# Batch-norm statistics of a graph network: 25 pieces after the first node loop, or two pieces per chunk inside it

## The diff under test

The 25 pieces of 500 nodes go. `take_statistics(c)` takes two pieces of 448 nodes of chunk c (the last piece has 404, without the padding). It is called inside the first node loop, behind the sums of chunk c + 1; the last two chunks are taken behind the loop. `stats` grows from 25 x 6 to 28 x 6 values per partition.

```diff
-BN_PARTS = 25
-BN_LEN = N // BN_PARTS
+
+BN_LAST = CW - (NPAD - N)
...
-        stats = sb("stats", [F, BN_PARTS * 6])
+        stats = sb("stats", [F, 2 * NC * 6])
...
-                if kind in AHEAD:
+                def take_statistics(c, last=False):
+
+                    v.wait_ge(hT_ready, c + (done + HT_EXTRA[k] + 1))
+                    v.sem_inc(v_go, 1)
+                    for b in range(2):
+                        n = BN_LAST if last and b else CW
+                        ins = nc.vector.bn_stats(stats[:, bass.ds(c * 12 + b * 6, 6)], big[0:F, bass.ds(c * (C * P) + b * CW, n)])
+                    if last:
+                        step.up(ins)
+
+                if kind == "gin":
+                    take_sums(0, 0, 0)
+                    with v.Fori(0, CTURNS - 1) as i:
+                        step.enter(i, 0)
+                        take_sums(i * 2 + 1, 1, i)
+                        take_statistics(i * 2)
+                        take_sums(i * 2 + 2, 0, i + 1)
+                        take_statistics(i * 2 + 1)
+                        step.leave(CTURNS - 1)
+                    take_sums(NC - 1, 1, CTURNS - 1)
+                    take_statistics(NC - 2)
+                    take_statistics(NC - 1, last=True)
+                elif kind in AHEAD:
...
-                            take_sums(c, h, i, free=kind != "gin")
-                            if kind != "gin":
-                                finish(c, h)
+                            take_sums(c, h, i, free=True)
+                            finish(c, h)
...
-                v.wait_ge(hT_ready, NC * (TURNED.index(k) + 1) + HT_EXTRA[k])
-                for s in range(BN_PARTS):
-                    ins = nc.vector.bn_stats(stats[:, s * 6:(s + 1) * 6], big[0:F, s * BN_LEN:(s + 1) * BN_LEN])
-                step.up(ins)
                 settle()
                 step.up(nc.vector.bn_aggr(bn[:, 0:2], stats[:]))
```

More of the change, by code:

```diff
@@ L48 @@
 assert U % 2 == 0
-assert BN_PARTS * BN_LEN == N and BN_LEN <= 512
+assert 0 < BN_LAST <= CW <= 512
 assert NC * C == J and NC % 2 == 0 and G % S == 0 and S % 2 == 0 and G1 % 2 == 0 and G1 * U1 == T and PAD_NODE >= N
```

## The computation

```python
for i in range(3):
    msg = x[src] * edge_atten
    agg = jax.ops.segment_sum(msg, dst, num_segments=n)
    h = agg + x
    h = h @ W1[i] + b1[i]
    mu = jnp.mean(h, axis=0)
    var = jnp.var(h, axis=0)
    h = (h - mu) * jax.lax.rsqrt(var + 1e-5) * gamma[i] + beta[i]
    h = jax.nn.relu(h)
    h = h @ W2[i] + b2[i]
    x = jax.nn.relu(h)
```

## Where the time went without the edit

| what | value |
|---|---|
| time, median of 3 | 25185.66 us |
| profiled execution: its own time / its span | 25220.11 us / 25218.3 us |
| GpSimd busy | 18546.2 us (74%) |
| VectorE busy | 8876.1 us (35%) |
| TensorE busy | 2068.0 us (8%) |
| ScalarE busy | 930.5 us (4%) |
| chain that ended last | GpSimd 30%, issue 11%, all else 1% or less each |

### One profiled run, no edit

The page is one execution under the profiler, slowest core; times in us unless marked ns, Lnnn a source line. Parts: engine busy times, 40 slices in busy tenths (PEclk is TensorE's granted clock), DMA queues, the critical chain, the costliest instruction groups (busy, mean ns, idle before and its releaser), DMA issues. The chain is left out here.

```text
span 25218.3 us, 143427 instructions
## 1 busy us (share of the span) xinstructions
PE 2068.0 (8%) x10124; PEld 1662.2 (7%) x10124; DVE 8876.1 (35%) x31525; ACT 930.5 (4%) x1379; POOL 18546.2 (74%) x18343
## 2 busy tenths in 40 slices
PE   2002000000100021111111200010010010001001
PEld 2001000000100021111111200000010010001001
DVE  5332222222222356666666422222233322332333
ACT  0000000000000011111111000000000000000000
POOL 4777777777777778888888477777767767776775
PEclk9999999999999965555555555555555555555555
DMA  3222222222222145455555322222212212221221
GB/s 130 52 52 52 79 79 77 71 78 79 57 52 52 44 115 104 103 102 104 103 102 104 119 52 52 51 51 52 52 48 52 52 46 52 52 52 44 52 52 42
DMA packets 1143023, 1743.23 MB, mean 69 GB/s; under 512 B 390041, under 2 KB 609059, under 8 KB 1142800
## 3 DMA queue, kind: packets, MB, share of 16 engines
q0 software_dynamic: 763520, 710.75, 17.5%
q1 hardware_dynamic: 379456, 1032.02, 11.3%
HBM read 868.05 MB, written 876.33 MB: 69 GB/s over the span
## 5 line engine op out<-in xcount | busy, mean ns | idle before, releaser
L464 POOL DMA_INDIRECT rows<-table,idx x14112 | 13427.5, 951 | 4915.6 <-issue 4915.6
L1179 DVE SCALAR_TENSOR_TENSOR rows<-rows,mask_g 128x64 f32<-128x64 f32 x14112 | 4021.8, 285 | 9324.2 <-DMA rows<-table,idx 7547.1
L513 POOL DMA_INDIRECT by_src<-big,add_idx x1568 | 2525.8, 1611 | 493.7 <-issue 476.4
L499 POOL DMA_INDIRECT rows<-table_s,idx x1568 | 1512.8, 965 | 478.5 <-issue 456.1
L1171 DVE TENSOR_TENSOR rows<-rows,edge_w 128x896 f32<-128x896 f32 x336 | 367.0, 1092 | 3361.2 <-DMA rows<-table,idx 3361.2
L656 PE MATMUL ps_last<-rows,chain 128*128 128x64 f32 x18 | 6.1, 445 | 16042.0 <-DVEq L1192 16042.0
L488 POOL DMA_INDIRECT agg<-partial,nidx x882 | 865.7, 982 | 289.6 <-issue 245.5
L769 PE MATMUL ps_main<-big,own 128*128 128x128 f32 x3136 | 727.7, 426 | 4263.1 <-ACT big L911 4263.1
L656 PEld LDWEIGHTS ps_last<-rows,chain 128*128 128x128 f32 x18 | 4.5, 312 | 16043.5 <-DVEq L1192 16043.5
L769 PEld LDWEIGHTS ps_main<-big,own 128*128 128x128 f32 x3136 | 679.3, 329 | 4311.6 <-issue 4311.6
L825 ACT COPY carry_rows<-ps_last 128x64 f32<-128x64 f32 x9 | 1.9, 213 | 18062.0 <-PE ps_last L656 18062.0
(11 more groups left out here) (186 smaller groups left out, 4706.3 us busy)
## 6 DMA issues: line engine op xcount, KB each, us to landing
partial<-rows SPq DMA_DIRECT2D x1008, 448.0 KB, 2.5
rows<-table,idx POOLq DMA_INDIRECT x14112, 2.5
fill_t<-zeros SPq DMA_DIRECT2D x224, 448.0 KB, 3.3
big<-sorted_src_row SPq DMA_DIRECT2D x196, 512.0 KB
big<-fill_t SPq DMA_DIRECT2D x196, 512.0 KB
partial<-own SPq DMA_DIRECT2D x196, 512.0 KB, 2.8
by_src<-zeros SPq DMA_DIRECT2D x112, 448.0 KB, 5.1
big<-by_src SPq DMA_DIRECT2D x112, 448.0 KB
```

Of the source, the lines that this page charges most:

```text
L464: pool.indirect_dma_start(out=rows[:, s, u * F:(u + 1) * F], out_offset=None, in_=table, in_offset=bass.IndirectOffsetOnAxis(ap=idx[:, s, ...
L499: pool.indirect_dma_start(out=rows_s[:, h, u * H:(u + 1) * H], out_offset=None, in_=table_s, in_offset=bass.IndirectOffsetOnAxis(ap=idx1[: ...
L513: pool.indirect_dma_start(out=by_src[u], out_offset=bass.IndirectOffsetOnAxis(ap=add_idx[:, h, u:u + 1], axis=0), in_=merged[:, h, u * H:( ...
L1179: step.up(nc.vector.scalar_tensor_tensor(rows[:, s, u * F:(u + 1) * F], before, mask_g[:, s, u:u + 1], rows[:, s, u * F:(u + 1) * F], ALU. ...
```

## Measured

The edit hardly moved the run time (-0.16%).

| | before | changed |
|---|---|---|
| time, median | 25185.95 us (22 runs, 25178.49 to 25192.02) | 25145.07 us (22 runs, 25140.09 to 25151.8) |
| ratio to before, 95% interval | | 0.9984, 0.9978 to 0.999 |
| profiled execution: own time / span | 25220.11 / 25218.3 us | 25141.64 / 25139.8 us |

The change saves 40.9 us, 0.16%: 25145.07 us is measured and 25145 us was forecast. The 95% interval of the ratio, 0.9978 to 0.999, excludes 1, so the gain is clear of the noise; its lower end would be a gain of 0.22%.

A forecast was written before the change was run, and what follows sets the result against it. GpSimd's seven gathers per chunk were taken to bound the first node loop, with serial VectorE statistics behind it. Saving 14.6 - 1.1 - 0.1 = 13.4 us in each of three layers, 40 us, gives 25145 us; range 25138 to 25154 us.

The forecast's parts named there:

- 13.4 us per layer: Behind the first node loop: 14.6 us of serial statistics less 1.1 for two remaining pieces and 0.1 for the aggregation.
- the forecast of 25145 us: Whole kernel: three layers save 40 us, 0.16% of 25185.66 us; 0.90 chance of staying within 0.2%.
- said to be free: In the first node loop: two pieces per chunk take at most 1.3 us of some 8 us of VectorE idle time.
- The way to slower: First node loop: gathers stall beside the statistics, 16.4 us per layer, 49 us in all, time about 25195 us.
- said never to wait for ScalarE in the loop: First node loop: chunk c's block is written by 20695.84, before the sums of chunk c+1 start at 20696.33.

The follow-up runs named there:

- the repeats: Changed kernel with every piece of chunks 0 to 12 taken four times in the loop: 25159.85 us, and 25157.53 us on the second chip.

## Afterwards

### Why the prediction was right

- The main cause: in each of three layers VectorE took 25 statistics pieces in a row behind the first node loop, with no other work beside them, and the change leaves two of them there. From the first of these pieces to the aggregation it was 14.63 us before and is 1.13 us after. The aggregation reads 168 values in place of 150 and takes 0.91 in place of 0.82 us. So 13.4 us per layer and 40.2 us in all are saved; 40.9 us (25185.95 to 25145.07) were measured. The prediction had 13.4 us per layer too. That the forecast of 25145 us was hit to 0.1 us is luck: single runs of the changed kernel lie 11.7 us apart, and on a second chip its median was 44.0 us below the kernel before.
- It is the place and not the size of the pieces: with the same 28 pieces, of 448 values and not of 500, put back behind the loop the kernel took 25194.35 us beside 25193.97 us for the kernel before on that chip.
- The pieces moved into the loop were said to be free, because VectorE idles about 8 us per chunk while GpSimd issues seven gathers. They are: GpSimd's gathers start 1.25 us apart, seven make 8.75 us per chunk, and VectorE's pieces fit into that time. From the sums of chunk 1 to those of chunk 13 the loop took 105.06 us before and 105.00 us after, while VectorE's work there rose from 8.48 to 21.03 us. With every piece of chunks 0 to 12 taken four times VectorE was busy for 58.89 us and the same stretch took 104.91 us. The same extra pieces placed behind the loop made the kernel 122.3 us slower than in it.
- The way to slower that the prediction named, gathers stalling beside the statistics (49 us), did not occur: GpSimd's 83 gathers in that stretch took 77.98 us before, 77.99 after and 77.98 with every piece four times. Its price was also too high: 28 x 0.584 us counts pieces of 500 values and the two pieces that stay behind the loop. At the 0.528 us that a piece took in a row of 28, the 26 pieces in the loop are 13.7 us per layer, 41 us in all, as much as the change saves. The Trainium skill, "SBUF — State Buffer", section "Who interferes with whom", says that a VectorE instruction with at most one input from SBUF, outside the two-port modes, does not contend with GpSimd. The statistics read one tile, and these traces agree, with GpSimd's 77.98 us; in which port mode the statistics ran, no trace shows.
- The pieces were said never to wait for ScalarE in the loop. In the kernel before, the block of chunk c was complete 0.49 us before the sums of chunk c + 1 started, and in the changed kernel only 3 of 42 pairs waited, the last of each layer. How much hangs on this order was seen with the lag removed: every pair waited about 7.8 us, chunks followed every 9.56 us in place of 8.75, and the median was only 7.1 us below the kernel before, with an interval (0.9988 to 1.0006) that includes no gain.
- What stays open: the kernel with every piece four times in the loop was 8.7 us above the changed kernel on the same chip, with the first node loops equally long. The runs of the two overlap. About 1 us of it lies behind the last aggregation (99.5 us to the end, 98.5 in the changed kernel there), and the edge gathers of the layers vary by some us from trace to trace; the cause was not found.

### What to carry to other kernels

A reduction that starts only when a loop has filled its input can be taken piecewise inside that loop, if the engine idles there. Read the idle time per turn and which wait ends it, and put the pieces behind the work that releases the next transfer, as was done here (the other order was not tried). What is gained is then only the serial stretch behind the loop, less the pieces that must stay, times the number of layers: here 13.4 us of a 25.2 ms program, however much busy time is moved. Check that the input of a piece is ready before the engine's next duty; where it is not, let the pieces lag by a turn: without the lag VectorE stood 7.8 us per chunk in the wait for ScalarE's block, the next sums stood behind that wait although their gather had landed, and a chunk took 9.56 us in place of 8.75.

### What the runs showed of the hardware

- A statistics piece of 448 values costs nearly what its length says: in a row, 28 pieces took 14.79 us and 25 pieces of 500 values 14.60 us, 0.528 and 0.584 us each. Their ratio is 0.904, that of the lengths 0.896 (0.893 with the shorter last piece), so cutting a row into 28 pieces instead of 25 added 0.19 us.
- In a few cases an execution takes nearly as much longer as this change saves. The profiled execution of before was 34 us over its median, and one of 11 runs of the changed kernel on the second chip took 25183.71 us where the median was 25148.84. In both, the edge gathers took more time: from the first to the last one of each of the nine phases, added up, 17724 and 17721 us, where the changed kernel's first trace has 17694. A change of 40 us is therefore read from its own stretch, not from two profiled spans.
- VectorE's additions of the sums can make a gather beside them longer. In the run without the lag, all 15 of the loop's gathers that began 0.06 to 0.20 us after the start of an addition, while it ran, took 1.23 to 1.36 us in place of 0.94, and 6 of the 24 that were under way when an addition began took 1.77 to 1.79 us. In the kernel before, in the changed kernel and in both runs with the repeats, 39 gathers of each were under way when an addition began, none began during one, and none took longer than 0.95 us. The statistics pieces made no gather longer: 72 gathers ran beside pieces alone in the changed kernel and 357 in the first run with the repeats, and none took longer than 0.96 us. Why 18 of the 24 kept their 0.94 us was not tried.
